# Attention's last steps and router's first steps in one stretch, in a transformer layer with 64 experts

## The diff under test

The attention's walks end after their 32nd step on every engine, and their remaining steps stand as the first ones (`last_pair`) in each iteration of the router's walk, for its first seven tiles. So in router iteration t the engines first compute the scores of pair 28 + t, turn pair 26 + t and attend pair 25 + t (counted from 0, as far as the pairs go), and then do the router's work. TensorE's two waits for the attention's end are replaced by waits at the steps that share a PSUM bank. ScalarE issues the loads of the first two tiles' rows, SyncE one tile ahead those of the others. The second buffer of spread keys moves out of `acc` into the shared arena, and the rotation's scratch moves into `acc`. The padding rows of two experts go out in one DMA in place of two.

```diff
+LAST = IMAGES // 2
+OPEN = 2 * PAIRS
...
-        kexp0, _n = carve(2 * PACK * CT, [2, PACK, CT], "a h t")
+        kexp1, _n = carve(0, [2, PACK, CT], "a h t")
+        kexp0, _n = carve(_n, [2, PACK, CT], "a h t")
         vrep, _n = carve(_n, [PAIRS, 2, D], "r i d")
         vbd, _n = carve(_n, [PAIRS, 2, HEADS, VW], "r i h w")
         assert _n <= SHARED_W
-        tmp, _n = carve(0, [4, CT], "n t")
-        assert _n <= 2 * PACK * CT
...
-        kexp = [kexp0, acc[:, :, :].rearrange("p t d -> p (t d)")[:, 0:2 * PACK * CT].rearrange("p (a h t) -> p a h t", a=2, h=PACK)]
+        kexp = [kexp0, kexp1]
+        tmp = acc[:, :, :].rearrange("p t d -> p (t d)")[:, 0:4 * CT].rearrange("p (n t) -> p n t", n=4)
...
+        def last_pair(step, behind):
+
+            def late(t, n, u):
+                k = t + behind if isinstance(t, int) else IMAGES
+                if k < IMAGES // 2:
+                    step(k, k // (2 * PAIRS), k % (2 * PAIRS))
+            return late
+
         def walk_pairs(eng, steps, before=()):
-            walk(eng, IMAGES // 2, steps, 2 * PAIRS, before=before)
+            walk(eng, IMAGES // 2, steps, 2 * PAIRS, before=before, hold=True)
...
-            pads = sent.rearrange("(b m) n -> b m n", m=P)
+            pads = sent[0:SPARE, :].rearrange("(e c m) n -> c m e n", c=CAP // P, m=P)[0]
+            zeros = xe[:, 0, 0, :].rearrange("p (a n) -> p a n", a=1).to_broadcast([P, 2, ROW])
             def set_pads(t, n, u):
-                for k in range(EXPERTS // (IMAGES // 2)):
-                    e = 2 * t + k
-                    first = e * (CAP // P)
-                    rows = pads[bass.ds(first, 1), :, :] if not isinstance(t, int) else pads[first:first + 1, :, :]
-                    sp.dma_start(rows.rearrange("a m n -> (a m) n"), xe[:, 0, 0, :]).then_inc(S["pads_out"], 16)
+                both = pads[:, bass.ds(2 * t, 2), :] if not isinstance(t, int) else pads[:, 2 * t:2 * t + 2, :]
+                sp.dma_start(both, zeros).then_inc(S["pads_out"], 16)
...
             def load_c(t, n, u):
-                if isinstance(t, int) and t < 2:
-                    pairs = -(-(t + 1) * P // (2 * SEQ))
+                if isinstance(t, int) and t <= OPEN:
+                    pairs = -(-(t + 1) * P // (2 * SEQ)) if t < OPEN else LAST
...
-            def store_last(t, n, u):
-                if isinstance(t, int) and t == IMAGES // 2 - 1:
-                    load_c(0, 0, 0)
-                    load_c(1, 0, 1)
-                store_a(t, n, u)
-
-            walk_pairs(sp, [(load_v, 0), (store_last, SETUP + 3), (set_pads, 0)])
+            walk_pairs(sp, [(load_v, 0), (store_a, SETUP + 3), (set_pads, 0)])
             sp.dma_start(sent[SPARE:SPARE + P, :], xe[:, 0, 0, :]).then_inc(S["pads_out"], 16)
-            for u in range(4):
-                sp.wait_ge(a_stored[u], 16 * 2 * CHUNKS * PAIRS // 4)
-
-            def load_rest(t, n, u):
-                if not isinstance(t, int) or t >= 2:
-                    load_c(t, n, u)
-
-            walk(sp, TILES, [(load_rest, 0)])
+
+            def load_next(t, n, u):
+                if not isinstance(t, int) or 1 <= t < TILES - 1:
+                    load_c(t + 1, n + u, 1 - u)
+
+            walk(sp, TILES - 1, [(last_pair(store_a, LAST - SETUP - 3), 0), (load_next, 0)], peel=OPEN)
...
-            walk(pool, TILES, [(power("r_var", "r_rstd", ve, rs), 1), (send, 5)])
+            walk(pool, TILES, [(last_pair(shift, LAST - SETUP), 0), (last_pair(mask_v, LAST - SETUP), 0), (power("r_var", "r_rstd", ve, rs), 1), (send, 5)], peel=OPEN)
...
+            for k in range(4):
+                act.wait_ge(a_stored[k], 32)
+            for t in range(2):
+                act.dma_start(ai[:, t, :], rows_of(a_dram, t)).then_inc(a_in[t], 16)
+                act.dma_start(hi[:, t, :], rows_of(h_dram, t)).then_inc(h_in[t], 16)
+
...
-            walk(act, TILES, [(h2T_out, 2), (aT_out, 0), (keep_h2, 2), (gate_out, 2), (shared_silu, 3), (copy_h2, 4)])
+            walk(act, TILES, [(last_pair(pT_out, LAST - SETUP - 2), 0), (h2T_out, 2), (aT_out, 0), (keep_h2, 2), (gate_out, 2), (last_pair(exps, LAST - SETUP), 0),
+                              (shared_silu, 3), (copy_h2, 4)], peel=OPEN)
...
             def load_rows(s, v, u):
-                    act.wait_ge(S["pads_out"], 16 * (EXPERTS + 1))
+                    act.wait_ge(S["pads_out"], 16 * (EXPERTS // 2 + 1))
...
-                if isinstance(t, int) and c == 0:
-                    dve.wait_ge(S["x_stats"], 2 * TILES)
...
-            walk(dve, TILES, [(r_sum, 1), (add_bias, 3), (r_start, 1), (group_max, 3), (r_aggr, 1), (group_top, 3), (r_eps, 1),
+            walk(dve, TILES, [(last_pair(soft, LAST - SETUP), 0), (last_pair(divide, LAST - SETUP - 3), 0), (r_sum, 1), (add_bias, 3), (r_start, 1), (group_max, 3), (r_aggr, 1), (group_top, 3), (r_eps, 1),
...
             def turn(t, n, u):
+                if isinstance(t, int) and t > LAST - 4:
+                    pe.wait_ge(S["h2T_out"], t - LAST + 4)
+                    pe.wait_ge(S["gate_sig"], t - LAST + 4)
...
+                if isinstance(t, int) and t > LAST - 3:
+                    pe.wait_ge(S["counted"], t - LAST + 3)
...
-            pe.wait_ge(S["attended"], CHUNKS * PAIRS)
-            pe.wait_ge(S["biased"], CHUNKS * PAIRS)
+            pe.wait_ge(S["q_mul"], 2 * CHUNKS)
...
             def turn_h2(t, n, u):
+                if isinstance(t, int) and t < 4:
+                    pe.wait_ge(S["pT_out"], LAST - 3 + t)
...
+                if isinstance(t, int) and t < 4:
+                    pe.wait_ge(S["attended"], LAST - 3 + t)
...
             def shared_up(t, n, u):
+                if isinstance(t, int) and t == 0:
+                    pe.wait_ge(S["biased"], LAST)
...
-            walk(pe, TILES, [(rank, 4), (turn_h2, 2), (turn_a, 0), (shared_down, 5), (gate, 2), (project, 0), (shared_up, 3), (table_turn, 4)])
+            walk(pe, TILES, [(last_pair(scores, LAST - SETUP), 0), (last_pair(turn, LAST - SETUP - 2), 0), (last_pair(attend, LAST - SETUP - 3), 0), (rank, 4), (turn_h2, 2), (turn_a, 0), (shared_down, 5), (gate, 2), (project, 0), (shared_up, 3), (table_turn, 4)])
             pe.wait_ge(S["gate_sig"], TILES)
             pe.wait_ge(S["counted"], TILES)
```

## The program it belongs to

```python
h = tok_ref(x, ...)                                   # two layernorms around a 768x256 product
h = layernorm(h + attn_ref(h, w_qkv, w_o, log_xi))    # 16 heads of 16, per image of 36 tokens
h = layernorm(h + ffn_ref(h, ...))

def attn_ref(x, ...):                                 # b images
    q, k, v = heads of x @ w_qkv                      # half of the heads rotated
    attn = softmax(q @ k.T * dh ** -0.5 + bias)       # causal mask and decay
    return (attn @ v) @ w_o

def ffn_ref(x, ...):
    shared = silu(x @ sg_w.T) * (x @ su_w.T) @ sd_w.T
    scores = sigmoid(x @ gate_w.T) + gate_bias
    # the best 4 of 8 groups, in them the best 6 experts, weights divided by their sum
    routed = sum over the 6 of w_e * ((silu(x @ eg_w[e].T) * (x @ eu_w[e].T)) @ ed_w[e].T)
    return shared + routed
```

## The kernel as it stood

| what | before |
|---|---|
| median of 3 executions | 738.41 us (735.52 to 740.53) |
| the profiled execution's own time | 737.71 us |
| its span | 735.6 us |
| TensorE matmul busy | 629.0 us, 86% |
| VectorE busy | 447.6 us, 61% |
| GpSimd busy | 428.1 us, 58% |
| ScalarE busy | 303.1 us, 41% |
| mean granted TensorE clock | 0.952 of full speed |

### Its profile

One profiled execution on the slowest core, in us unless ns is written; L12 is line 12 of the kernel. 1 busy time (PEld: TensorE's weight loads), 2 busy tenths in 40 slices (PEclk: granted clock), 3 DMA queues, 4 the chain that ended last, 5 costly groups with the idle time before them and its releaser, 6 DMA issues.

```text
span 735.6 us, 18163 instructions
## 1 busy us (share of the span) xinstructions
PE 629.0 (86%) x4372; PEld 524.8 (71%) x4373; DVE 447.6 (61%) x1612; ACT 303.1 (41%) x635; POOL 428.1 (58%) x496
## 2 busy tenths in 40 slices
PE   6999999999878676766429999999999999994685
PEld 5788667778656565655318888888888888883553
DVE  3866378888739777777743445545445445443574
ACT  0122455655527666565403333343333333331122
POOL 2666376676712777777751555555655566555243
PEclk9999999999959999998968999999999999998799
DMA  8996276555531443332235676866776655552894
GB/s 293 368 298 204 72 191 174 154 133 145 145 116 59 125 136 129 125 119 99 104 122 151 229 233 182 267 181 227 216 236 205 185 161 162 165 158 87 326 398 174
DMA packets 85817, 133.36 MB, mean 181 GB/s; under 512 B 13584, under 2 KB 65040, under 8 KB 85776
## 3 DMA queue, kind: packets, MB, share of 16 engines
q1 hardware_dynamic: 39792, 66.23, 29.2%
q10 hardware_dynamic: 32544, 29.81, 13.9%
q0 software_dynamic: 13440, 36.83, 13.8%
HBM read 134.21 MB, written 54.83 MB: 257 GB/s over the span
## 4 chain that ended last, share of the span: by engine, by line
PE 53%; issue 18%; POOL 16%; DMA 4%; DVE 4%; ACT 3%; SPq 1%; ACTq 0%; POOLq 0%; DVEq 0%
PE bank L1302 20%; PE bank L1318 9%; PE bank L1280 5%; PE bank L1104 5%; POOL dispatched_rows L516 5%; POOL shared L496 5%; PE bank L1243 3%; POOL rs L467 3%; PE bank L1310 2%; POOL sc L504 2%; ACT dsp L638 2%; PE bank L1122 2%; PE bank L1213 1%; DMA dispatched_rows<-dsp,desti 1%; DMA xe<-dispatched_rows 1%
## 5 line engine op out<-in xcount | busy, mean ns | idle before, releaser
L526 POOL DMA_INDIRECT expert_rows<-shared,ids x172 | 165.1, 960 | 132.2 <-DVE shared L1063 99.5
L1302 PE MATMUL bank<-shared,pr 128*128 x688 | 164.6, 383 | 0.0
L1302 PEld LDWEIGHTS bank<-shared,pr 128*128 128x128 f32 x688 | 125.2, 192 | 14.1 <-issue 0.4
L1053 DVE TENSOR_SCALAR kept_ids<-xe,lowest,cst 128x1 uint32<-128x1 uint32 x172 | 39.1, 269 | 149.6 <-ACT pr L653 141.8
L516 POOL DMA_INDIRECT dispatched_rows<-dsp,desti x108 | 106.8, 989 | 31.8 <-issue 30.9
L467 POOL TENSOR_TENSOR rs<-ve,minus_half 128x1 f32<-128x1 f32 x72 | 50.0, 696 | 90.7 <-DVE ve L734 89.3
L647 ACT ACTIVATE pr<-bank 128x512 f32<-128x512 f32 x86 | 51.4, 598 | 90.6 <-PE bank L1280 88.0
L1318 PE MATMUL bank<-shared,pr 128*128 x344 | 88.4, 380 | 0.0
L653 ACT ACTIVATE pr<-bank 128x256 f32<-128x256 f32 x86 | 33.0, 384 | 101.7 <-PE bank L1302 101.7
L1280 PE MATMUL bank<-cst,xe 128*128 128x128 f32 x344 | 52.7, 277 | 10.8 <-DMA xe<-dispatched_rows 10.8
L1318 PEld LDWEIGHTS bank<-shared,pr 128*128 128x128 f32 x344 | 58.7, 190 | 4.5
(11 more groups left out here) (171 smaller groups left out, 1166.9 us busy)
## 6 DMA issues: line engine op xcount, KB each, us to landing
shared<-w_moe SPq DMA_DIRECT2D x172, 384.0 KB
xe<-dispatched_rows ACTq DMA_DIRECT2D x172, 129.0 KB
shared<-expert_rows SPq DMA_DIRECT2D x18, 768.0 KB, 5.9
dispatched_rows<-xe SPq DMA_DIRECT2D x65, 129.0 KB, 2.9
shared<-patches_t SPq DMA_DIRECT2D x18, 384.0 KB, 5.1
shared<-patches SPq DMA_DIRECT2D x18, 384.0 KB, 5.6
shared<-v_rows SPq DMA_DIRECT2D x96, 72.0 KB
expert_rows<-shared,ids POOLq DMA_INDIRECT x172
```

The lines of the kernel that those rows point to most:

```text
L526: pool.indirect_dma_start(ys, bass.IndirectOffsetOnAxis(ap=ids2[:, u, i:i + 1], axis=0), ye[:, u, i, :], None).then_inc(y_sent[u], 16)
L1302: last = pe.matmul(banks[2 + u % 2][:, i * 2 * INTER:(i + 1) * 2 * INTER], xeT[:, u % 2, i, c, :], w[:, c * 2 * INTER:(c + 1) * 2 * INTER] ...
```

## A guess before measuring

From 235 us GpSimd's indirect stores bound the router, so only an earlier first store counts: 18 us sooner at VectorE's floor, less about 2.5 us, saves 15.5 us; 738.4 - 15.5 = 722.9 us, range 717 to 730.

## On the chip

New time over old: 0.9944, so faster.

The changed kernel takes 734.78 us (median of 20 executions, 730.80 to 738.58) where the kernel before, timed beside it, takes 739.71 us (20 executions, 735.04 to 742.70). The ratio is 0.9944, 95% interval 0.9930 to 0.9958: 4.9 us less by the medians, about a third of what was forecast. One execution varies by several microseconds: the profiled one took 736.56 us, more than the median, and the profiled one of the kernel before took 737.71 us, less than its median.

The account below looks back on a forecast made before the run.

Parts of the forecast that it names:

- the 15.5 us that were forecast: Saving from laying the attention's last seven steps over the router's start: first indirect store near 219.5 us, not 235.0 us.
- the end moves with the first indirect store: Router from 235 us: GpSimd's 108 indirect stores bound it, so the end moves as much as the first store.
- VectorE's work of 27.0 us is the floor, plus 2.5 us: Merged stretch before the first store: VectorE's 10.67 + 3.47 + 12.85 us of work, plus an estimated 2.5 us.
- GpSimd's work ahead of the small power operations: First merged iterations: GpSimd's 11.51 us for the last pairs delays operations VectorE waits for; about 2.5 us added.
- the padding rows are worth nothing, since their bytes are the same: Pad stores, two experts' rows in one DMA: they carry the same bytes, so they were given nothing.
- 18 us as free to hide: Attention's last steps and router's start: at VectorE's floor the first store comes at 217 us, 18 us sooner.
- the moved buffers change nothing: New buffer places change no duration and were given nothing; only the slower case had them slow the attention's steps.

## Review

### Why the prediction was wrong

**The main cause.** The kernel became 4.9 us faster, and one small part of the change brings most of that by itself: with the padding rows of two experts in one DMA and nothing else changed, the kernel took 734.6 us against 738.3 of the kernel before beside it. The merge of the attention's and the router's steps, the part meant by the 15.5 us that were forecast, brought 1.7 us alone (736.6 against 738.3, with the padding rows in 64 DMAs) and about 1 us on top of the fused pads, which the intervals don't separate from nothing. It was held back in the first place by the load of the first attended rows, which ScalarE issued too late. With that load moved from ScalarE into SyncE's part of the attention's 16th step (the early load, below) the kernel took 728.9 us against 738.7, twice the gain. What the early load would bring without the merge was not tried: there too TensorE waits for these rows, 2.97 us in the kernel before.

**That the end moves with the first indirect store: right.** This holds in the pair of profiles: from the first to the last store it takes 145.0 us, 144.7 before, and from the last store to the end 355.8 us, 355.9 before. It is not exact: in the profiled executions of the six other kernels the part behind the last store took 357.5 to 359.6 us, up to 3.7 us more, and why is not shown.

**That VectorE's work of 27.0 us is the floor, plus 2.5 us: wrong, the step that failed.** The stretch from the 29th pair's scores to the first store was put at about 29.8 us and measured 42.6 us (45.3 us before). Summing busy time gives a floor, but the merged stretch is a chain through all engines, and I priced only one hand-over in it, GpSimd's work ahead of the small power operations that VectorE waits for. The 2.5 us for it did not show: VectorE waits 1.3 us for these operations from 190 to 234 us, as it did before. What did show is TensorE: from 190 to 235 us VectorE is busy for 29.2 of 45 us and waits 7.8 us for scores and 5.0 us for values. Three things were left out:

- *The first load.* I read its cost off the kernel before as something that goes away with the merge. It moved: TensorE idles 2.89 us for `ai`, its clock falls from 2.4 to 1.2 GHz right after (0.54 granted from 196 to 211 us), and the first iteration takes 8.35 us, in which the early load takes 4.20. Of the 12.8 us by which the stretch missed, the early load returned 8.0 us in the trace. By the medians it is worth 4.9 us (each kernel against the one before beside it) to 5.9 us; the profiled execution of the changed kernel was itself 1.8 us above its median. With four products that nobody reads, run in the wait, the clock stayed at 1.00 until 209 us, but the kernel took 734.1 us against 738.7, no gain over the changed kernel: so the early load brings more than the clock of the first iterations. How its gain divides between the wait and the four issues that ScalarE no longer makes was not tried.
- *ScalarE's tables.* The last two exponentials now stand between the router's sigmoid and silu, and from 209 us to the experts ScalarE loads a table 37 times in place of 34, 1.28 us each. The Trainium skill, page "ScalarE: Activation LUTs", section "What ACT_TABLE_LOAD costs", puts a load at about 1283 ns, and the trace agrees (1283 ns). With two pairs' exponentials computed as sigmoids the kernel took 733.2 us against 738.7, 0.6 us more gain than the changed kernel's, inside the noise: that the loads cost time is seen in the trace, what they cost the kernel is not shown.
- *The order of TensorE and VectorE.* VectorE's iteration now begins with a division that needs the pair's values from TensorE, and these stand behind the previous iteration's shared-expert product. The rows' places of the first tile were ready at 227.9 us, but the store came at 233.9, behind ScalarE's copy (231.1 us) and a power operation that waited for this chain (232.9 us). With the early load the fourth and fifth iterations still took 7.2 and 9.1 us, where the router's iteration before took 5.9 us (first transposes at 227.2 and 233.1 us); in a part of the fifth TensorE's clock was low (its projection took 2.02 us in place of 1.08). This part was read from traces only; no run changed the order.

**That the padding rows are worth nothing, since their bytes are the same: wrong.** They brought 3.7 us alone. I looked at bytes, and the cost was in issues. SyncE's queue was full in the kernel before: seven issues per step, 3.0 us of issuing in a step of 3.7 us, and not one wait for another engine from 140 to 190 us. The store of the 24th pair's attended rows was issued 8.5 us after the rows were ready, so VectorE waited 6.8 us for such stores between 186 and 212 us; with the fused pads the store follows after 1.9 us and that wait is gone. The Trainium skill, page "DMA: Bandwidth & Descriptors", section "Issuing engines are not separate DMA queues", says that starting DMAs from several engines only saves the time that a sequencer takes to start them, "which is usually small relative to the DMA itself". For one DMA this case's traces agree: a pad store lands a median of 2.9 us after its issue, and issuing it takes a median of 0.36 us. But issues of one queue add up: seven of them filled 3.0 of the 3.7 us of a step.

**Both parts remove the same wait.** The merge was to hide idle time of the attention's last steps, and a part of this idle time was the wait for stores that the fused pads remove. I counted 18 us as free to hide; with the pads fused alone the stretch is already 41.0 us and not 45.3. With the merge and 64 DMAs of padding rows the wait is gone too. That the gains therefore add up to less is not shown: the times give 3.7 and 1.7 us alone and 4.9 us together, within the noise of the sum.

**That the moved buffers change nothing: right, by what the runs separate.** With them and the fused pads the kernel gained 4.1 us (734.7 against 738.7), with the pads alone 3.7 us (734.6 against 738.3).

### What to carry to other kernels

When two pipelines are laid over each other, write down the first iteration of the merged one, engine by engine, with every load that it waits for: a load whose data has long been there should be issued many steps ahead; in the program of an engine that is in the chain its issues hold that engine too. Count issues as well as bytes: a queue that never waits for another engine may be full, and then one DMA in place of two can be worth more than a rebuilt schedule (here 3.7 us against 1.7). And price each part of a change on its own, since two parts that remove the same wait need not add.

### What the runs showed of the hardware

- An issue of a plain DMA holds ScalarE's instruction stream too: four of them took 0.35 to 0.60 us each, and the next activation started 1.70 us late.
- One idle gap of 2.9 us on TensorE, after a stretch in which it was nearly always busy, was followed by half the clock (matmuls of 1.23 us in place of 0.71); it was busy for 13.4 of the next 15 us. With the gap filled by products that nobody reads the clock was 1.00 there and fell to 0.86 later, from 209 to 221 us. How long the slow work lasts differs: about 13 us in this trace, about 6 us behind a gap of 2.93 us with the padding rows in 64 DMAs, and about 6 us behind one of 2.67 us with two exponentials computed as sigmoids.
